# A graph-network kernel: last edge stage in a new order, both ReLU halves on ScalarE, one VectorE instruction folded away

## The diff under test

1. P_e8: TensorE's order in a turn becomes transposes of block k, matmul of k-1, variance of k-3, rows of k-4, centring (y) of k-2. VectorE's order becomes source of block k, norm's end (`last`) of block k-4, which was k-3, and segment sums of k-1. ScalarE and the DMA queue keep their orders.
2. P_e1 and P_d1: the second half of the hidden layer is rectified by ScalarE, right behind the first half, and no longer by VectorE.
3. P_e7: the multiplication by dinv and the ReLU, two VectorE operations, become one.

```diff
@@ P_e7
-        P_e7 = Phase(sems, BLOCKS, {"hid": 1, "evs": 1, "evd": 1, "msg": 1, "scan": 4, "vec": 3, "relu1": 1, "h": 1,
+        P_e7 = Phase(sems, BLOCKS, {"hid": 1, "evs": 1, "evd": 1, "msg": 1, "scan": 4, "vec": 2, "relu1": 1, "h": 1,
@@ TensorE, P_e8
-            in_turn(pe, P_e8, [(1, g), (3, var), (4, rows), (2, y), (0, tr)])
+            in_turn(pe, P_e8, [(0, tr), (1, g), (3, var), (4, rows), (2, y)])
@@ ScalarE, P_e1 and P_d1
                 act(P_e1.B["c"][:, u, :], at_bank(P_e1, u, 0), ACT.Relu, bias=K["b1"]).then_inc(P_e1.s("relu0"), 1)
+                act(P_e1.B["d"][:, u, :], at_bank(P_e1, u, 1), ACT.Relu, bias=K["b1"]).then_inc(P_e1.s("relu1"), 1)
...
+                P_d1.free(ac, "out", i, u)
+                act(P_d1.B["d"][:, u, :], at_bank(P_d1, u, 1), ACT.Relu, bias=K["b1"]).then_inc(P_d1.s("relu1"), 1)
@@ VectorE, P_e1 and P_d1
-            def relu(i, u):
-                P_e1.free(dv, "g", i, u)
-                P_e1.wait(dv, "hid", P_e1.at(i, u))
-                relu_hidden(P_e1, i, u, 1, "d")
...
-            in_turn(dv, P_e1, [(2, sums), (1, relu), (0, source)])
+            in_turn(dv, P_e1, [(2, sums), (0, source)])
...
-            in_turn(dv, P_d1, [(2, layer), (0, sums), (1, relu), (3, last)])
+            in_turn(dv, P_d1, [(2, layer), (0, sums), (3, last)])
@@ VectorE, P_e7
-                own(P_e7, "vec", n, tt(c, c, by, ALU.mult), 3)
-                v.tensor_scalar(c, c, 0.0, None, ALU.max).then_inc(P_e7.s("relu1"), 1)
+                v.scalar_tensor_tensor(out=c, in0=c, scalar=0.0, in1=by, op0=ALU.max, op1=ALU.mult).then_inc(P_e7.s("relu1"), 1)
@@ VectorE, P_e8
-            in_turn(dv, P_e8, [(3, last), (1, sums), (0, source)])
+            in_turn(dv, P_e8, [(0, source), (4, last), (1, sums)])
```

More of the change, by code:

```diff
@@ L2109, in sums @@
                 tt(P_d1.B["f"][:, u, :], P_d1.B["f"][:, u, :], P_d1.B["dinv"][:, u, :], ALU.mult).then_inc(P_d1.s("vec"), 1)
[L2111 to L2114, removed]
             def layer(i, u):
```

## The computation

```python
def gcn_conv(x, W, b, src, dst, n):                 # layer 0, twice
    h = x @ W; norm = dinv[s] * dinv[d]
    return jax.ops.segment_sum(h[s] * norm[:, None], d, num_segments=n) + b
h = jax.nn.relu(gcn_conv(z, W1, b1, src, dst, n))   # 64 -> 128
x_hat = gcn_conv(h, W2, b2, src, dst, n)            # 128 -> 64

def _gcn_layer(x, row, col, ew, W, b):              # layer 3, twice
    h = x @ W.T + b
    norm = dis[r] * w * dis[c]                      # dis = deg ** -0.5, self loops with weight 1
    return jax.ops.segment_sum(norm * h[r], c, num_segments=n)
h = jax.nn.relu(_gcn_layer(x, row, col, edge_weight, W1, b1))
out = jax.nn.sigmoid(_gcn_layer(h, row, col, edge_weight, W2, b2))

x = _layernorm(x + _L0_gnn_ref(...)); ...; x = _layernorm(x + _L3_gnn_ref(...))
```

## The kernel as it stood

| | |
|---|---|
| time, median of 3 (lowest to highest) | 3908.99 us (3903.78 to 3911.61) |
| profiled execution: own time, span | 3909.41 us, 3907.8 us |
| busy: PE, DVE, ACT, POOL | 71%, 61%, 54%, 59% of the span |
| stage P_e1 | 977 to 1143 us, 25 blocks |
| stage P_d1 | 1145 to 1333 us, 25 blocks |
| stage P_e7 | 2796 to 2972 us, 25 blocks |
| stage P_e8 | 3336 to 3660 us, 25 blocks; a turn in its middle takes 12.7 us (matmuls of line 1055 start at 3486.54, 3499.28, 3511.96) |
| one VectorE operation on 128x500 | 0.68 us (line 2044, mean), 0.74 us for the ReLU of line 1949 |
| one ScalarE ReLU of 128x500 | 0.68 us (line 1417) |

### One profiled run, no edit

One profiled execution on the slowest core, in us unless ns is written; L12 is line 12 of the kernel. 1 busy time (PEld: TensorE's weight loads), 2 busy tenths in 40 slices (PEclk: granted clock), 3 DMA queues, 4 the chain that ended last, 5 costly groups with the idle time before them and its releaser, 6 DMA issues.

```text
span 3907.8 us, 48773 instructions
## 1 busy us (share of the span) xinstructions
PE 2756.7 (71%) x7642; PEld 1173.0 (30%) x7642; DVE 2381.3 (61%) x4067; ACT 2113.1 (54%) x3413; POOL 2287.1 (59%) x1910
## 2 busy tenths in 40 slices
PE   2964899988656698125788766656667999455795
PEld 1423222222221244111233332222223455222342
DVE  2987333322878687776455596443596777555474
ACT  0222466655113344878788766445425888344584
POOL 6787777778838884018884004787004888287046
PEclk9985899999879899557899877768888999677897
DMA  5339655545867797445555474476694443687242
GB/s 137 95 93 278 194 162 167 156 137 172 263 217 206 202 298 230 154 158 173 160 173 168 151 247 130 105 234 187 203 275 143 126 113 112 186 204 200 85 116 75
DMA packets 418917, 672.64 MB, mean 172 GB/s; under 512 B 111401, under 2 KB 336410, under 8 KB 418688
## 3 DMA queue, kind: packets, MB, share of 16 engines
q1 hardware_dynamic: 327360, 591.46, 49.4%
q0 software_dynamic: 91456, 80.17, 9.1%
HBM read 404.51 MB, written 296.98 MB: 180 GB/s over the span
## 4 chain that ended last, share of the span: by engine, by line
PE 41%; DVE 22%; ACT 12%; issue 12%; POOL 5%; DMA 4%; DVEq 1%; SPq 1%; ACTq 0%; POOLq 0%
PE banks L1055 30%; DVE bufs L2044 8%; ACT bufs L1423 5%; PE banks L1068 4%; POOL gat L938 4%; DVE bufs L2029 4%; PE banks L1051 3%; PE banks L1106 3%; ACT bufs L1425 2%; DVE bufs L2032 2%; DVE bufs L1944 1%; ACT bufs L1616 1%; DMA tab<-rows_out 1%; DVEq L40 1%; DVE bufs L2284 1%
## 5 line engine op out<-in xcount | busy, mean ns | idle before, releaser
L938 POOL DMA_INDIRECT gat<-tab,gidx x1000 | 1336.2, 1336 | 350.2 <-issue 305.2
L1055 PE MATMUL banks<-bufs,mats 128*128 128x500 f32 (+1 forms) x1850 | 839.7, 672 | 323.4 <-DVE bufs L2445 145.0
L2044 DVE TENSOR_TENSOR bufs<-bufs 128x500 f32<-128x500 f32 x800 | 537.1, 679 | 159.4 <-ACT bufs L1706 52.8
L938 POOL DMA_INDIRECT gat<-in_x,gidx x400 | 525.6, 1314 | 140.7 <-issue 129.2
L1055 PE MATMUL banks<-bufs,C 128*128 128x500 f32 x750 | 423.0, 695 | 241.2 <-DVE bufs L2044 147.5
L1055 PE MATMUL banks<-bufs,J 128*128 128x500 f32 x1050 | 530.7, 632 | 30.1 <-ACT bufs L1417 30.0
L1055 PEld LDWEIGHTS banks<-bufs,mats 128*128 128x128 f32 (+1 forms) x1850 | 270.0, 204 | 816.0 <-issue 366.7
L1423 ACT ACTIVATE bufs<-banks,cols 128x500 f32<-128x500 f32 x525 | 350.7, 668 | 285.1 <-PE banks L1055 284.9
L929 POOL COPY gidx<-src_info 125x16 int32 (+2 forms) x65 | 16.5, 254 | 791.7 <-DMA tab<-rows_out 788.4
L1015 POOL DMA_INDIRECT out<-gat,gidx x200 | 251.8, 1259 | 226.4 <-issue 211.6
L1944 DVE SCALAR_TENSOR_TENSOR bufs<-banks,cols,bufs 128x500 f32<-128x500 f32 x225 | 165.4, 735 | 341.0 <-ACT bufs L1425 340.9
(11 more groups left out here) (235 smaller groups left out, 3842.8 us busy)
## 6 DMA issues: line engine op xcount, KB each, us to landing
x<-bufs SPq DMA_DIRECT2D x200, 250.0 KB
bufs<-x SPq DMA_DIRECT2D x200, 250.0 KB
tab<-rows_out SPq DMA_DIRECT2D x125, 256.0 KB
rows_in<-ov SPq DMA_DIRECT2D x125, 256.0 KB
ov<-gat POOLq DMA_DIRECT2D x60, 512.0 KB
bufs<-rows SPq DMA_DIRECT2D x200, 125.0 KB
bufs<-in_xt SPq DMA_DIRECT2D x100, 250.0 KB
out<-rows_out SPq DMA_DIRECT2D x100, 224.0 KB
```

The costliest lines, as they stand in the source:

```text
L938: po.indirect_dma_start(dst[0:TILE, u, at, :], None, source, bass.IndirectOffsetOnAxis(ap=gidx[:, u, t:t + 1], axis=0), bounds_check=bound ...
L1055: return mm(dst, w, v, start=True, stop=True)
L2044: return v.tensor_tensor(out, a, b, op)
```

## On the chip

Slower: a run takes 2.8% more time than it did.

| | before | after |
|---|---|---|
| time, median (lowest to highest) | 3909.24 us (3903.78 to 3911.61, 4 runs) | 4015.22 us (4014.05 to 4021.87, 4 runs) |
| ratio to before, 95% interval | | 1.0277 (1.0259 to 1.0294) |
| profiled execution: own time, span | 3909.41, 3907.8 us | 4014.07, 4012.5 us |

The kernel became slower by 106 us. That is the side that was forecast, but 56 us were predicted, and the time lies 5 us above the range.

A forecast was written before the change was run, and what follows sets the result against it. P_e8 was taken to decide, bound by a loop through the DMA queue: 3909 + 92 lost there - 34 gained in other stages = 3967 us. Predicted 3965 us, between 3890 and 4010, with chance 0.77 for slower.

The forecast's parts named there:

- The round: P_e8, through the DMA queue: eviction, store, loads, source, last, rows, y, eviction; 16.9 us, perhaps 16.4, 3.7 over today.
- The landing: P_e8: last load lands 11.5 us after the eviction's end; the factors source needs land just ahead, about 10 us.
- The emptier queues: P_e8: with emptier queues the loop takes perhaps 16.4 us instead of 16.9.
- TensorE's clock: P_e8: y on TensorE was put at 2.0 us of the loop; the prediction named no clock.
- The number of rounds: P_e8: 3.7 us more a turn, taken times 25, is 92 us lost.
- The gains: Other stages: 10 us each in P_e1 and P_e7, 14 in P_d1, 34 us in all.
- the ceiling of 18 us a stage: P_e1, P_d1, P_e7: VectorE loses 0.74, 0.74 and 0.68 us a turn, at most 18 us a stage.
- the gather as a limit: Stage after P_d1: its gather may take back some of the 14 us counted for P_d1.
- The rival: P_e8: loads land within the turn, turn 9.5 us, 80 us less, kernel 3795 us; chance 0.18 for faster.

## Looking back

### Why the prediction had the side right and the size wrong

**The main cause.** The new order of the last edge stage closed a round through SyncE's in-order DMA queue, and that round took 19.85 us a turn where a turn took 12.7 us. In that queue the loads of block k+1 stand behind the store of block k-4, which waits for that block's eviction. Before the change the norm's end of a block came a turn earlier than its rows, and `source` (a block's first VectorE step, which reads the loaded factors) came last in its turn, so the loads had over a turn to land. After it, `source` of block k comes first, and in the same turn follow the norm's end and the rows of block k-4, the y matmuls of block k-2 and, behind y's square in ScalarE's order, the eviction of block k-4; only then do the loads for the next `source` go out. VectorE stood 12.8 us of each turn waiting for loads, while the DMA engines' share in the stage fell from 0.71 to 0.51. The stage grew by 126 us; the rest of the kernel gained 21, which leaves the 106 us by which the kernel became slower. Two runs show it: with the old order put back in this stage alone the kernel took 3890.6 us; with the changed orders kept and only the loads issued ahead of the store in the queue it took 3818.0 us and a turn fell to 10.0 us, about half. The round in that kernel still takes 19.8 us from eviction to eviction, but spans two turns. Load on the DMA engines is not the cause: this last kernel moves the same bytes at a share of 0.90. A third kernel, run once, with the norm's end at a lag of three again and `source` still first, took 3884.7 us at 12.9 us a turn.

**The round was foreseen, its length was not.** The prediction added up one turn as one round: from the eviction of a block's rows through store, loads, `source`, the norm's end, rows (TensorE's transposes) and y (TensorE's centring matmuls) to the next eviction. It made that 16.9 us and cut it to 16.4; it was 19.85.

| step of the round | predicted, us | measured, us |
|---|---|---|
| eviction's end to `source` | 10 | 11.45 (3492.35 to 3503.80) |
| `source` and `last` | 2.8 | 2.68 (3483.95 to 3486.63) |
| rows, up to y's start | 1 | 1.07 (3486.63 to 3487.70) |
| y matmuls | 2.0 | 3.54 |
| y's end to eviction's end | 1.1 | 1.11 |
| allowance for emptier queues | -0.5 | none |

Three steps failed, by about 3.5 us a turn in all.

- *The landing.* The factors were taken to land 10 us after the eviction's end, 1.5 us ahead of the last load at 11.5. That 11.5 was counted from 3494.0, one turn of 12.7 us before the next eviction's end; the trace of the kernel before has that eviction ending at 3493.56, so it was 11.9. In the changed kernel the loads of a batch go out within 3.6 us (3493.47 to 3497.03); the second factor load, issued just ahead of the last one, took 7.75 us from its issue and had landed 11.3 us after the eviction's end (3503.68), and `source` began at 11.45.
- *The emptier queues.* The queue was to be emptier, and loads to land faster, in a longer turn. It was emptier only between the batches: from a batch's first load to the factors' landing (3493.5 to 3503.7) the DMA share was 0.88, and the last load took 7.8 us (median) where it took 7.3 before.
- *TensorE's clock.* The 2.0 us for the y matmuls came from a row at a granted clock of 0.92. In the kernel before TensorE stood idle for 6.4 us ahead of two other steps, the block's matmul and the variance; those ran at 0.50, and y came behind them. In the changed kernel an idle time of the same length, 6.5 us of waiting for the norm's end, stands right ahead of the rows and y, and the granted clock was 0.50, 1.2 GHz, in the idle stretch and throughout rows and y. It rose only behind them, to 0.81 on average over 5.5 us without a matmul, and the next matmuls ran at 0.50 again (3496.85 to 3501.30). Windows show it, two of the kernel before over matmul and variance and over y, and three of the changed kernel over the idle stretch, over rows and y, and behind them:

```profile
3499.28:3502.70 3.42, 3.42 (x4) 1.51 (x5) 0.00 (x0) 0.00 (x0) 2.81 (x3) 0.50 0.99 217
3503.63:3505.63 2.00, 2.00 (x7) 1.02 (x7) 1.19 (x2) 0.74 (x2) 1.68 (x3) 0.92 0.76 177
```

```profile
3480.20:3486.60 6.40, 0.00 (x0) 0.00 (x0) 2.59 (x5) 1.30 (x2) 5.18 (x5) 0.50 0.53 88
3486.60:3491.30 4.70, 4.55 (x8) 2.02 (x8) 4.30 (x8) 0.02 (x1) 0.75 (x1) 0.50 0.05 9
3491.30:3496.80 5.50, 0.00 (x0) 0.00 (x0) 0.04 (x1) 4.24 (x5) 0.80 (x2) 0.81 0.55 171
```

The Trainium skill, page "TensorE: Matmul & The Clock Gate", part 1, says that a gate gives an idle array half of its 2.4 GHz and a busy one all of it; the trace agrees on the two levels, with 3.54 us at a granted clock of 0.50 for the same four matmul records that took 2.00 us at 0.92 before.

**The number of rounds was a second error, the other way.** The difference of a turn was taken 25 times. At the measured 7.15 us that would be 179 us, and the stage lost 126. The loads of the first five blocks stand behind no store, so 20 turns pay: from the first store to the 21st the changed kernel took 392.2 us (3357.38 to 3749.55) and the kernel before 252.1 us (3380.96 to 3633.08), 140 us more. Ahead of the first store and behind the 21st it was 14 us faster than the kernel before. So a round too short and too many of them hid a part of each other, and it is partly luck that the forecast was only 50 us off: with the predicted 3.7 us a turn, 20 turns and 14 us given back, the loss in this stage would have been put at 60 us and not 92.

**The gains: 34 us predicted, 21 at the start of the last edge stage.** In the first layer's source-side stage, a VectorE ReLU moved to ScalarE saved 15.6 us where 10 were put down, and in the last layer's first half one VectorE instruction less saved 12.3 us where 10 were: the DMA share rose to 0.92 and 0.93, so the DMA engines gave more than was allowed them. In the first layer's destination-side stage 14 us were put down and 32.9 saved, beyond the ceiling of 18 us a stage that the prediction drew from VectorE's time alone: in the chain of waits before, TensorE's matmuls (1.07 us) stood behind the ReLU in each of three turns (1230 to 1252 us), and the prediction had named that wait without a price. How the 32.9 us divide was not shown. But the next stage gave back 36.5. It reads rows that GpSimd gathers from the end of the source-side stage on, and the gather takes 377 us before and 380 after, though the stages beside it changed. That next stage ended 54 us behind the gather's end both times (1514.8 to 1568.5, 1499.6 to 1553.2). With the ScalarE ReLU in the destination-side stage alone the kernel took 3914.8 us against 3912.8, a ratio of 1.0004 (0.9993 to 1.0014): this part is worth nothing here. The prediction had named the gather as a limit that may take some back; it took all. The other 6.5 us lost, in stages whose code is the same, and 3.2 us gained ahead of the first changed stage, were not traced to a cause.

**The rival.** The chance given to "faster", with the stage at 9.5 us a turn, was for the loads to land within the turn. They did not, but the turn that it named is real: with the loads ahead of the store the stage ran at 10.0 us a turn. The new order was sound for the engines and wrong for the queue.

### What to carry to other kernels

In a software pipeline any list that is worked off in order can close a round, and here the DMA queue was one: where stores and loads share an in-order queue, write down which eviction stands ahead of each load and count how many turns lie between that eviction and the load's first reader. Moving the reader to the head of a turn, and the step that feeds the eviction behind it into the same turn, can close a round that no compute engine's order shows. And a stage made faster gained nothing here, because the next one reads from a background pass that sets its own end; look at that pass's end first.

### What the runs showed that was not expected

- One change of order in the queue, the loads ahead of the store, was worth 197 us on the changed kernel (4015.2 to 3818.0 us) and makes it 2.4% faster than the kernel before (0.9759, 0.9743 to 0.9775), with no change to any engine's work.
- The last load of a batch took 7.3, 7.8 and 7.8 us to land (medians) in the kernel before, the changed one and the one with the loads ahead of the store, at DMA shares of 0.71, 0.51 and 0.90 over the stage: here the mean share said little about that load's landing time.
